# Attention and a mixture of experts: when GpSimd splits the next expert's weights

## The diff under test

GpSimd's two subtractions per expert become four, each over half of one weight matrix (128 x 1024), and the first of them waits until all eight hidden tiles of the running expert are written. ScalarE's cast of the first weights moves from behind the third tile's GELU to behind the sixth's, and that of the second weights from behind the fifth's to behind the eighth's. The semaphores for the two matrices are separate: each load waits for its own buffer's remainders, and the next expert's second layer, not its first, waits for the remainders of the second weights.

```diff
@@ -1073,9 +1074,12 @@
             def load_weights(e):
                 if e >= 2:
-                    sp.wait_ge(s_wlo, 2 * (e - 1))
-                sp.dma_start(raw1, w1_d[e].rearrange("(k p) n -> p k n", p=P)).then_inc(s_w, 16)
-                sp.dma_start(raw2, w2_d[e].rearrange("(k p) n -> p k n", p=P)).then_inc(s_w, 16)
+                    sp.wait_ge(s_w1lo, KC * (e - 1))
+                sp.dma_start(raw1, w1_d[e].rearrange("(k p) n -> p k n", p=P)).then_inc(s_w1, 16)
+                if e >= 2:
+                    sp.wait_ge(s_w2lo, KC * (e - 1))
+                sp.dma_start(raw2, w2_d[e].rearrange("(k p) n -> p k n", p=P)).then_inc(s_w2, 16)
 
             load_rows(0)
             sp.dma_start(b1[:], b1_d).then_inc(s_b1, 16)
@@ -1103,15 +1107,26 @@
 
         @block.gpsimd
         def _(pool):
-            def weight_remainders(e):
-                for n, (raw_w, parts_w) in enumerate(((raw1, w1s[e % 2]), (raw2, w2s[e % 2]))):
-                    pool.wait_ge(s_whi, 2 * (e - 1) + n + 1)
-                    pool.tensor_tensor(parts_w[:, 1], raw_w, parts_w[:, 0].bitcast(F32),
-                                       ALU.subtract).then_inc(s_wlo, 1)
+            def remainder(e, t):
+                k = t % KC
+                if t < KC:
+                    pool.wait_ge(s_w1hi, e)
+                    pool.tensor_tensor(w1s[e % 2][:, 1, k], raw1[:, k], w1s[e % 2][:, 0, k].bitcast(F32),
+                                       ALU.subtract).then_inc(s_w1lo, 1)
+                else:
+                    part = slice(HK // KC * k, HK // KC * (k + 1))
+                    pool.wait_ge(s_w2hi, e)
+                    pool.tensor_tensor(w2s[e % 2][:, 1, part], raw2[:, part],
+                                       w2s[e % 2][:, 0, part].bitcast(F32), ALU.subtract
+                                       ).then_inc(s_w2lo, 1)
 
             for e in range(EXPERTS):
                 if e + 1 < EXPERTS:
-                    weight_remainders(e + 1)
+                    pool.wait_ge(s_hid, HK * (e + 1))
+                    for t in range(2 * KC):
+                        remainder(e + 1, t)
                 pool.wait_ge(s_index, e + 1)
                 if e:
 
@@ -1147,7 +1162,7 @@
             for e in range(EXPERTS):
                 if e:
-                    pe.wait_ge(s_wlo, 2 * e)
+                    pe.wait_ge(s_w1lo, KC * e)
                 for m in range(HK):
                     n = HK * e + m
                     if n >= 2:
@@ -1163,6 +1178,9 @@
                                                 xe[e % 2][:, a, k, CH * h:CH * (h + 1)],
                                                 start=k == 0 and i == 0, stop=k == KC - 1 and i == 2)
                     ins.then_inc(s_h, 1)
+                if e:
+                    pe.wait_ge(s_w2lo, KC * e)
                 for t in range(ST):
                     if e + 1 < EXPERTS:
                         for tt in TURNS[t]:
@@ -1181,13 +1199,19 @@
 
         @block.scalar
         def _(act):
-            def weight_half(e, n):
-                raw_w, parts_w = ((raw1, w1s[e % 2]), (raw2, w2s[e % 2]))[n]
-                act.wait_ge(s_w, 32 * e)
+            def first_half(e):
+                act.wait_ge(s_w1, 16 * e)
                 if e >= 2:
+                    act.wait_ge(s_h, HK * (e - 1))
+                act.copy(w1s[e % 2][:, 0], raw1).then_inc(s_w1hi, 1)
+            def second_half(e):
+                act.wait_ge(s_w2, 16 * e)
+                if e >= 2:
                     act.wait_ge(s_y, ST * (e - 1))
-                act.copy(parts_w[:, 0], raw_w).then_inc(s_whi, 1)
+                act.copy(w2s[e % 2][:, 0], raw2).then_inc(s_w2hi, 1)
 
             act.preload_act_table(ACT.Gelu)
             act.wait_ge(s_b1, 16)
@@ -1200,8 +1224,10 @@
                         act.wait_ge(s_hid, n - NH + 1)
                     act.activation(hraw[n % NH][:].rearrange("p (h n) -> p h n", h=2), hp[n % 2][:, :, 0:CH],
                                    ACT.Gelu, bias=b1[:, e, m:m + 1]).then_inc(s_gelu, 1)
-                    if e + 1 < EXPERTS and m in (2, 4):
-                        weight_half(e + 1, m // 2 - 1)
+                    if e + 1 < EXPERTS and m == 5:
+                        first_half(e + 1)
+                if e + 1 < EXPERTS:
+                    second_half(e + 1)
                 for t in range(ST):
                     act.wait_ge(s_biased, ST * e + t + 1)
                     if t == 0 and e >= 2:
```

More of the change, by code:

```diff
@@ L1045, in experts @@
         tp = [ctx.enter_context(nc.psum_tensor(f"tp{i}", [P, HALF], F32)) for i in range(2)]
-        s_b1, s_bias, s_w = sem("s_b1"), sem("s_bias2"), sem("s_w")
-        s_whi, s_wlo = sem("s_whi2"), sem("s_wlo2")
+        s_b1, s_bias = sem("s_b1"), sem("s_bias2")
+        s_w1, s_w1hi, s_w1lo = sem("s_w1"), sem("s_w1hi"), sem("s_w1lo")
+        s_w2, s_w2hi, s_w2lo = sem("s_w2"), sem("s_w2hi"), sem("s_w2lo")
         s_rows = [sem(f"s_rows{i}") for i in range(2)]
```

## What the kernel has to compute

```python
x = layernorm(x + attention(x))                    # 4 x 1024 x 256
gates = softmax(x_flat @ router_w + router_b)      # 4096 x 8
# the top two experts of each token, at most capacity (640) tokens per expert
buf[e, slot] = x_flat[token]                       # 8 x 640 x 256
h = gelu(einsum('ecd,edh->ech', buf, w1) + b1)     # w1: 8 x 256 x 1024
out = einsum('ech,ehd->ecd', h, w2) + b2           # w2: 8 x 1024 x 256
y[token] = sum over its experts of gate * out
x = layernorm(x + y)
```

## Where the time went without the edit

| what | before |
|---|---|
| median of 3 runs | 1161.22 us (1160.54 to 1163.66) |
| the profiled execution | 1160.08 us |
| its span in the trace | 1158.3 us |
| busy: TensorE matmuls | 953.9 us, 82% |
| busy: VectorE | 689.9 us, 60% |
| busy: ScalarE | 647.7 us, 56% |
| busy: GpSimd | 435.3 us, 38% |
| mean granted TensorE clock, share of full speed | 0.914 |

### Profiler output for the unedited kernel

One profiled execution on the slowest core, in us unless ns is written; L12 is line 12 of the kernel. 1 busy time (PEld: TensorE's weight loads), 2 busy tenths in 40 slices (PEclk: granted clock), 3 DMA queues, 4 the chain that ended last, 5 costly groups with the idle time before them and its releaser, 6 DMA issues. The chain is left out here.

```text
span 1158.3 us, 19340 instructions
## 1 busy us (share of the span) xinstructions
PE 953.9 (82%) x7589; PEld 537.6 (46%) x7589; DVE 689.9 (60%) x1119; ACT 647.7 (56%) x750; POOL 435.3 (38%) x294
## 2 busy tenths in 40 slices
PE   4499999999998998997999987831578898889870
PEld 2233333433433433432434432331478898889870
DVE  5846375477585378586368551374367656775536
ACT  1168977767786776776776777800213331333224
POOL 1454062152077053068144043035144544445321
PEclk8799999999999999999999998955688988899895
DMA  5466343042363342344323233101444343442228
GB/s 196 169 219 230 118 159 135 18 157 73 119 217 119 115 151 78 119 148 152 123 99 128 81 107 113 45 23 35 159 110 110 69 93 92 107 110 27 23 34 280
DMA packets 67094, 134.94 MB, mean 116 GB/s; under 512 B 8467, under 2 KB 40148, under 8 KB 66224
## 3 DMA queue, kind: packets, MB, share of 16 engines
q1 hardware_dynamic: 47520, 84.55, 21.9%
q0 software_dynamic: 19472, 49.04, 14.6%
HBM read 71.95 MB, written 61.95 MB: 116 GB/s over the span
## 5 line engine op out<-in xcount | busy, mean ns | idle before, releaser
L520 ACT ACTIVATE prob<-spsum 128x1024 f32<-128x1024 f32 x512 | 492.6, 1021 | 168.6 <-PE spsum L683 156.6
L707 PE MATMUL opsum<-prob,val 128*17 128x512 f32 x2048 | 272.6, 604 | 10.4 <-DVE oraw L939 9.8
L683 PE MATMUL spsum<-area_q 32*128 32x512 f32 x1536 | 141.2, 434 | 19.3 <-ACT prob L520 10.6
L683 PE MATMUL spsum<-stacks 32*128 32x512 f32 x1536 | 135.5, 430 | 5.4 <-ACT prob L520 4.9
L683 PEld LDWEIGHTS spsum<-area_q 32*128 32x128 f32 x1536 | 73.0, 186 | 140.3 <-ACT prob L520 76.4
L441 POOL TENSOR_TENSOR onorm<-oraw,oden 128x512 f32<-128x512 f32 x32 | 42.2, 1318 | 248.7 <-DVE oden L946 248.0
L683 PEld LDWEIGHTS spsum<-stacks 32*128 32x128 f32 x1536 | 72.7, 185 | 122.4 <-ACT prob L520 75.9
L410 POOL TENSOR_TENSOR square<-raw 128x512 bf16<-128x512 f32 x32 | 60.3, 1885 | 173.7 <-DVE raw L793 173.5
L946 DVE RECIPROCAL oden<-oden 128x256 f32<-128x256 f32 x64 | 112.2, 1753 | 2.2
L1121 POOL DMA_INDIRECT sum_scratch<-eo,add_idx x40 | 62.1, 1554 | 131.9 <-ACT eo L1210 131.9
L1201 ACT ACTIVATE hraw<-hp,b 128x640 f32<-128x640 f32 x64 | 50.9, 795 | 86.7 <-DVE hid L1283 46.9
(11 more groups left out here) (168 smaller groups left out, 1165.8 us busy)
## 6 DMA issues: line engine op xcount, KB each, us to landing
split_scratch<-area_s POOLq DMA_DIRECT2D x56, 512.0 KB
stacks<-split_scratch SPq DMA_DIRECT2D x32, 512.0 KB
area_k<-in_w SPq DMA_DIRECT2D x16, 1024.0 KB, 7.5
area_q<-split_scratch SPq DMA_DIRECT2D x28, 512.0 KB, 5.2
dispatched<-blank POOLq DMA_DIRECT2D x1, 5300.0 KB, 23.4
rows<-dispatched SPq DMA_DIRECT2D x8, 662.5 KB, 4.2
xT<-in_xT SPq DMA_DIRECT2D x4, 1024.0 KB, 8.2
res<-in_x SPq DMA_DIRECT2D x4, 1024.0 KB, 8.5
```

Of the source, the lines that this page charges most:

```text
L520: act.activation(prob[u % NPB][:], spsum[u % NSB][:].rearrange("p a n -> p (a n)"), ACT.Exp, scale=HD ** -0.5).then_inc(s_exp, 1)
L683: ins = pe.matmul(spsum[u % NSB][:, j % 2, :], kst[par][rows, a, P * kt:P * (kt + 1)], qst[par][rows, b, cols], start=i == 0, stop=i == 2 ...
L707: ins = pe.matmul(opsum[32 * j:32 * j + HD + 1, :], val[b % 2][:, kt, h0 + j, :], prob[(2 * s + j // 2) % NPB][:, HALF * (j % 2):HALF * (j ...
```

## Timing with the edit

New time over old: 0.950, so faster.

The changed kernel takes 1103.58 us (median of 8 runs, 1099.82 to 1105.24) against 1160.88 us before (8 runs beside it, 1157.94 to 1164.11): 57.3 us less, a ratio of 0.950 with a 95% interval of 0.9483 to 0.9518.

What follows compares the result with a forecast made beforehand. TensorE was taken to set the expert stage's pace, waiting for VectorE's hidden tiles. Gains of 48 us (overlap) and some 10 us (pace, first expert), less 4 us (cast), net 54 us: 1107 us, range 1099 to 1124.

Steps and rivals of the forecast that it cites:

- The cost of the overlap: Expert's first layer: remainders beside VectorE's hidden-tile work delay the last hidden tile by 6.8 us per expert, 48 us in seven.
- the cast's delay: First layer: ScalarE's cast after the sixth tile delays the last hidden tile by perhaps 0.6 us, 4 us in all.
- TensorE's slow pace after its wait: TensorE's second tile, 4.22 us against about 3.0 for later ones, should run at full pace, gaining about 1 us per expert.
- The first expert: It loses more than the others before the change; its extra gain and TensorE's pace together give some 10 us.
- No blocking in the second layer: Second layer: VectorE's work reads PSUM, so remainders moved there should not block it; an attention addition kept its 0.69 us.
- The slack of GpSimd's chain: Four quarters, some 9.4 us, end before the second layer does; later adds to memory have the next first layer as slack.
- The rival of the forecast: Every quarter blocks second-layer VectorE work, returning 9.4 us; late adds and casts cost 1 to 2 us per expert: 1172 us.

## Looking back

### Why the prediction was right

**Main cause.** The forecast was 1107 us, 54 us less than before; measured were 1103.6, 57.3 less. The kernel is faster because GpSimd's subtractions no longer run while VectorE works on hidden tiles. While such a subtraction (4.6 to 4.8 us, both operands in SBUF) ran, VectorE's cast of a hidden tile lasted 4.33 us instead of 0.49, ending 0.34 us after GpSimd, and the subtraction behind it, held by GpSimd's next one, 5.05 us instead of 0.83: 8.1 us lost in each of six experts. A run settles it: the old kernel with one line added, by which GpSimd waits for the eight hidden tiles, took 1109.6 us against 1165.7 beside it, a ratio of 0.952 where the whole change has 0.950. With everything changed but the place it took 1164.0 us, a ratio of 0.999. This is the mechanism that the forecast named.

**The cost of the overlap, forecast at 6.8 us per expert less 0.6 for ScalarE's cast.** Measured: the last hidden tile is written 16.70 us after the first layer's start instead of 23.28, so 6.58 us with the cast's delay in it. That delay is smaller than forecast: 16.70 against 16.45 us in the last expert, which prepares no weights and has no such cast, is 0.25 us. The hold of 8.1 us cost the old kernel only 6.8 (23.28 against 16.45), since VectorE spent 1.27 us on each later tile where TensorE delivered one every 1.76, and so made up some of it. When the hold was moved to the last two tiles (late casts, no wait for the hidden tiles), all of its 7.8 us arrived and the kernel took 1175.7 us, 1.0% slower than before.

**TensorE's slow pace after its wait, forecast at about 1 us per expert.** This term was too small: from the last hidden tile to the next expert's first layer pass 12.57 us instead of 14.24 in the mean of the six experts from the second to the seventh, 1.67 us less. Before, in the fourth expert (first layer from 943.0), the granted clock was 1.00 in the first layer, 0.50 from 963.8 to 966.3, after TensorE had waited for hidden tiles, and 0.68 in the mean of the second row tile (967.4 to 971.6), whose 24 products took 4.22 us. After the change it is 1.00 in each of these experts, with no idle time, and 24 products take 3.0 to 3.2 us.

**The first expert, forecast to gain more than the others.** Some 10 us for the pace and the first expert together, of which 7 are the pace, leave about 3 us extra for it. Its time fell from 40.65 to 31.63 us, 9.0 us against 8.2 for the others, so the extra was 0.8. In it the GpSimd subtractions had fallen on two tiny operations, the copy of the gates and the step behind it (5 elements in each partition): 4.59 and 4.41 us instead of 0.17 each. The hidden tiles stood behind them, then GELU, and TensorE waited 7.28 us for GELU.

**No blocking in the second layer, the forecast's main risk.** Right: VectorE's casts, subtractions and additions there took at most 0.43 us in all eight experts, beside GpSimd's quarters too. Each reads PSUM and at most one SBUF operand. The evidence for it had been thin: the addition in attention that the forecast went by had begun 0.05 us before the GpSimd subtraction, so its rows could not show what happens to a VectorE operation issued while GpSimd runs. The Trainium skill, page "SBUF — State Buffer", section "Who interferes with whom", says that a VectorE instruction with at most one SBUF input, outside its two-port modes, does not contend with GpSimd, and that one with two SBUF inputs contends with a GpSimd instruction that reads SBUF. The trace agrees on both: 0.42 us for the addition of PSUM and SBUF, 5.05 us for the subtraction of two SBUF tiles. The cast of a hidden tile reads a single SBUF operand and was held all the same (4.33 us), while the cast of a turned tile out of PSUM kept its 0.42; whether it ran in a two-port mode stands in no row, and no run here isolates what makes the difference between the two casts.

**The slack of GpSimd's chain.** Right: the quarters take 9.5 us after the last hidden tile and end 3 us ahead of the next first layer (977.2 against 980.2). The adds to memory start behind them and run into that layer; TensorE waits for nothing there. The rival of the forecast, blocked additions and late adds at 1172 us, did not appear. Its figure does not follow from its own terms either: 9.4 us in each of seven experts on top of 1107 would be 1173 us before the late adds and casts.

**The sum.** 8.24 us in each of six experts and 9.0 in the first are 58.5 us from the starts of the experts; 57.3 by the medians; 54 forecast. The forecast of the cast's delay and of TensorE's pace understated the gain by about 1 us per expert, and the first expert's extra overstated it by about 2 in all; that these errors offset in part is luck. The remaining parts of the change are worth little by the medians (a ratio of 0.952 without them, 0.950 with them, the intervals overlapping). In the trace without them, of the slowest of four executions (1114.4 us), six experts took 8.1 us more, since early casts waited up to 2.9 us for later loads.

### What to carry to other kernels

An operation that lasts many times as long as its sisters of the same shape (here 4.33 us against 0.49) may be held and not working, as here: look for the engine whose instruction ends just before it, and move that instruction to a stage where the victim's operands come from elsewhere, here from PSUM. Cutting the blocker into smaller pieces did not help, since the victim had an operation ready for each piece: 7.9 us lost with quarters, 8.1 with halves. And where a hold falls counts as well as its length: early in the chain part of it was caught up (6.8 of 8.1 us arrived), at the end all of it arrived (7.8 of 7.8). The slower clock behind it came on top in both cases, 1.7 and 2.1 us per expert.

### What the runs showed of the hardware

In the run with quarters in the old place (1164.0 us) GpSimd was slowed as well: its second-weight quarters lasted 2.58 to 2.98 us against 2.38 to 2.40 beside operations on PSUM. The Trainium skill, page "SBUF — State Buffer", section "Who interferes with whom", says of VectorE in a two-port mode and GpSimd that whichever issues first holds the shared pair of ports for its whole instruction and the other blocks fully. The trace agrees in the order of the work, one VectorE operation per GpSimd quarter, in turn, and shows it of the subtractions with two SBUF operands too; the ports themselves stand in no row.

Before the change the granted clock fell to 0.50 (the 1.2 GHz level) in each of the six experts from the second to the seventh, behind waits of no more than 2.63 us with short pieces of work between them. Behind waits of 2.56 and 4.82 us, in the run with late casts and no wait for the hidden tiles, it stood at 0.50 from 1015.2 to 1021.0, and behind one wait of 2.88 us, in the old kernel with the one line added, from 905.1 to 911.1. In the changed kernel, in the experts after the first, TensorE never waited for a hidden tile and the clock was 1.00 throughout.
